# A mixture of experts on one core: all experts for all tokens, or sorted pairs of token and chosen expert

### Which function is being tuned?

```python
xf = x.reshape(-1, 128)                                  # 2048 tokens
ys = _geglu(xf @ Ws1 + bs1) @ Ws2 + bs2                  # shared, 2 x 256 wide
logits = (xf @ Wr + br) / TAU
top_val, top_idx = jax.lax.top_k(logits, 2)
top_w = jax.nn.softmax(top_val, axis=-1)
w = jnp.einsum('nke,nk->ne', jax.nn.one_hot(top_idx, 12), top_w)
h = jnp.einsum('nd,edh->enh', xf, We1) + be1[:, None, :] # 2 x 384 wide
yE = jnp.einsum('enh,ehd->end', _geglu(h), We2) + be2[:, None, :]
yr = jnp.einsum('end,ne->nd', yE, w)
return ys + yr                                           # x + tanh(g_ffn[1]) * this
```

### What does the change do?

The top two experts of each token give 4096 pairs of token and expert. The kernel counts the pairs of each expert with products with ones, gives each pair a slot so that each expert begins on a multiple of 128, and builds with one-hot products the list of the tokens of each of 43 tiles of 128 slots. GpSimd gathers a tile's rows from a copy of the normed tokens in HBM by an indexed transfer; TensorE turns them; up and down products run for that tile alone, with the weights of its expert chosen by a register; an indexed transfer puts the results into a buffer in HBM in the order of tokens (spare slots go to rows behind it). At the end both results of each token are read back, weighted and added. The shared expert still runs on four blocks of 512 tokens, put between the tiles at 8, 16, 24 and 32. ScalarE scales the expert weights itself, in place of GpSimd, and all of them are split before the first tile. The semaphores of the four layer norms become one set. Slots that are not used, and unused tiles, are computed like the others.

```diff
-AHEAD = 4
+TILES = (2 * NB * S + NE * (P - 1)) // P
+ROWS = 2 * NB * S + TILES * P
+XRING = 6
+YRING = 4
+SHARED_AT = (8, 16, 24, 32)
...
-        "e_wr": [D, NE], "e_br": [P, NE], "e_b1": [P, NE, 2 * RC], "e_bs1": [P, 2 * SC], "e_b2": [NE, D],
+        "e_wr": [D, NE], "e_br": [P, NE], "e_b1": [P, NE, 2 * RC], "e_bs1": [P, 2 * SC], "e_b2": [P, NE, D],
         "e_ws1": [D, 2 * HSH], "e_ws2": [P, SC, D], "e_w1": [D, NE, 2 * HRT], "e_w2": [P, NE, RC, D]})
...
+        tokens = nc.dram_tensor("ex_tokens", (NT * P, D), F32).ap()
+        made = nc.dram_tensor("ex_made", (ROWS, D), F32).ap()
...
+            @block.sync
+            def _(sp):
+                sp.dma_start(tokens.rearrange("(t p) d -> p t d", p=P), xn[:, :, :]).then_inc(tokens_out, 16)
+                for i in range(YRING):
+                    sp.wait_ge(scattered[i], 16 * len(range(i, TILES, YRING)))
+                rows = made[0:2 * NT * P, :].rearrange("(k t p) d -> p k t d", k=2, p=P)
+                for q in range(NBLK):
+                    ts = slice(q * BT, (q + 1) * BT)
+                    for k in range(2):
+                        sp.dma_start(yt[:, k, ts, :], rows[:, k, ts, :]).then_inc(y_in[q], 16)
+                for q in range(NBLK):
+                    ts = slice(q * BT, (q + 1) * BT)
+                    sp.wait_ge(block_done, q + 1)
+                    sp.dma_start(out[:, ts, :], x[:, ts, :]).then_inc(stored, 16)
+                sp.wait_ge(stored, 16 * NBLK)
...
+                    pool.wait_ge(w_scaled, e + 1)
                     pool.tensor_tensor(wl[:, e, :], w1[:, e, :], wh[:, e, :], ALU.subtract).then_inc(w_split, 1)
...
+                def gather(j):
+                    if j >= XRING:
+                        pool.wait_ge(turned, j - XRING + 1)
+                    pool.indirect_dma_start(xs[:, j % XRING, :], None, tokens[:, :],
+                                            bass.IndirectOffsetOnAxis(take[:, j:j + 1], 0)
+                                            ).then_inc(gathered[j % XRING], 16)
+                def scatter(j):
+                    pool.wait_ge(y_kept, y_unit(j) + 1)
+                    pool.indirect_dma_start(made[:, :], bass.IndirectOffsetOnAxis(put[:, j:j + 1], 0),
+                                            ys[:, j % YRING, :], None).then_inc(scattered[j % YRING], 16)
...
+                pool.wait_ge(tokens_out, 16)
+                pool.wait_ge(take_ready, 1)
+                for j in range(XRING):
+                    gather(j)
+                pool.wait_ge(put_ready, 1)
+                for j in range(TILES):
+                    scatter(j)
+                    if j + XRING < TILES:
+                        gather(j + XRING)
...
+                def turn(j):
+                    pe.wait_ge(gathered[j % XRING], 16 * (j // XRING + 1))
+                    if j >= 2:
+                        pe.wait_ge(x_lo, j - 1)
+                    pe.transpose(pt[:, j % 2, 0:P], xs[:, j % XRING, :], ident[:, :]).then_inc(turned, 1)
+                def up(j):
+                    u, e = up_unit(j), which[j]
+                    pe.wait_ge(x_lo, j + 1)
+                    if u >= 2:
+                        pe.wait_ge(up_kept, u - 1)
+                    for bank, half in ((pg, 1), (pa, 0)):
+                        for c in range(RC):
+                            cols = slice(half * HRT + c * P, half * HRT + (c + 1) * P)
+                            acc = bank[:, u % 2, c * P:(c + 1) * P]
+                            hi, lo = wh[:, bass.ds(e, 1), cols], wl[:, bass.ds(e, 1), cols]
+                            pe.matmul(acc, hi, xsh[:, j % 2, :], start=True, stop=False)
+                            pe.matmul(acc, hi, xsl[:, j % 2, :], start=False, stop=False)
+                            ins = pe.matmul(acc, lo, xsh[:, j % 2, :], start=False, stop=True)
+                    ins.then_inc(up_full, 1)
...
+                def down(j):
+                    y, e = y_unit(j), which[j]
+                    pe.wait_ge(up_kept, up_unit(j) + 1)
+                    if y >= 2:
+                        pe.wait_ge(y_kept, y - 1)
+                    for c in range(RC):
+                        ins = pe.matmul(py[:, y % 2, 0:D], hidden[:, j % 2, c, :], w2[:, bass.ds(e, 1), c, :],
+                                        start=(c == 0), stop=(c == RC - 1))
+                    ins.then_inc(y_full, 1)
...
+                pe.wait_ge(chosen_ready, 1)
+                pe.matmul(pa[:, 0, 0:NT * NE], ones[:, :], chosen[:, :, :].rearrange("p t e -> p (t e)"),
+                          start=True, stop=True).then_inc(ranks_full, 1)
+                pe.matmul(pg[:, 0, 0:NT * NE], earlier[:, :], chosen[:, :, :].rearrange("p t e -> p (t e)"),
+                          start=True, stop=False)
+                for t in range(NT - 1):
+                    ins = pe.matmul(pg[:, 0, (t + 1) * NE:NT * NE].rearrange("p (t e) -> p t e", e=NE), ones[:, :],
+                                    chosen[:, t:t + 1, :].to_broadcast([P, NT - 1 - t, NE]),
+                                    start=False, stop=(t == NT - 2))
+                ins.then_inc(ranks_full, 1)
+                for k in range(2):
+                    pe.wait_ge(onehots, k + 1)
+                    for t in range(NT):
+                        ins = pe.matmul(py[:, 0, 0:TILES], in_lane[:, k, t, :], in_tile[:, k, t, :],
+                                        start=(k == 0 and t == 0), stop=(k == 1 and t == NT - 1))
+                ins.then_inc(map_full, 1)
+                pe.wait_ge(expert_ready, 1)
+                which = [pe.value_load(expert[0:1, j:j + 1], min_val=0, max_val=NE - 1) for j in range(2)]
+                pe.wait_ge(w_split, NE)
+                turn(0)
+                turn(1)
+                up(0)
+                pe.wait_ge(put_ready, 1)
+                for j in range(TILES):
+                    if j + 2 < TILES:
+                        which.append(pe.value_load(expert[0:1, j + 2:j + 3], min_val=0, max_val=NE - 1))
+                        turn(j + 2)
+                    if j + 1 < TILES:
+                        up(j + 1)
+                    if j + 1 in SHARED_AT:
+                        for c in range(SC):
+                            up_shared(SHARED_AT.index(j + 1), c)
+                    down(j)
+                    if j in SHARED_AT:
+                        down_shared(SHARED_AT.index(j))
...
+                def rows_hi(j):
+                    act.wait_ge(turned, j + 1)
+                    if j >= 2:
+                        act.wait_ge(up_full, up_unit(j - 2) + 1)
+                    act.activation(xsh[:, j % 2, :], pt[:, j % 2, 0:P], ACT.Copy, scale=SPLIT).then_inc(x_hi, 1)
+                def gelu(j):
+                    u, e = up_unit(j), which[j]
+                    act.wait_ge(up_full, u + 1)
+                    for c in range(RC):
+                        cols = slice(c * P, (c + 1) * P)
+                        ins = act.activation(gl[:, u % 2, cols], pg[:, u % 2, cols], ACT.Gelu,
+                                             bias=b1[:, bass.ds(e, 1), RC + c], scale=UNSPLIT)
+                    ins.then_inc(gelu_done, 1)
...
+                for e in range(NE):
+                    act.activation(wh[:, e, :], w1[:, e, :], ACT.Copy, scale=SPLIT).then_inc(w_hi, 1)
+                    act.wait_ge(w_hi, e + 1)
+                    act.activation(w1[:, e, :], w1[:, e, :], ACT.Copy, scale=SPLIT).then_inc(w_scaled, 1)
...
+                dve.tensor_tensor(chosen[:, :, :], best[:, 0, :, :], best[:, 1, :, :], ALU.add).then_inc(chosen_ready, 1)
+                dve.tensor_tensor(gap[:, :], top[:, 1, :], top[:, 0, :], ALU.subtract).then_inc(gap_ready, 1)
+                dve.wait_ge(ranks_full, 1)
+                c.step(dve.tensor_reduce(count[:, :], pa[:, 0, 0:NT * NE].rearrange("p (t e) -> p e t", t=NT),
+                                         AX_X, ALU.add))
...
+                dve.wait_ge(ranks_full, 2)
+                c.step(dve.scalar_tensor_tensor(place[:, :, :], begin[:, None, :].to_broadcast([P, NT, NE]), float(P),
+                                                pg[:, 0, 0:NT * NE].rearrange("p (t e) -> p t e", t=NT),
+                                                ALU.mult, ALU.add))
...
+                for k in range(2):
+                    c.step(dve.tensor_tensor(is_tile[:, k, :, :], mark[:, k, :, None].to_broadcast([P, NT, TILES]),
+                                             marks[:, None, :].to_broadcast([P, NT, TILES]), ALU.is_equal))
+                    c.step(dve.tensor_tensor(in_tile[:, k, :, :], is_tile[:, k, :, :],
+                                             token[:, k, :, None].to_broadcast([P, NT, TILES]), ALU.mult))
+                    dve.tensor_tensor(in_lane[:, k, :, :], lane[:, k, :, None].to_broadcast([P, NT, P]),
+                                      lanes[:, None, :].to_broadcast([P, NT, P]), ALU.is_equal).then_inc(onehots, 1)
...
```

(187 more changed lines are left out.)

268 lines of the change are left out of this document (116 added, 152 removed).

### What did one profiled run look like?

The page is one execution under the profiler, slowest core; times in us unless marked ns, Lnnn a source line. Parts: engine busy times, 40 slices in busy tenths (PEclk is TensorE's granted clock), DMA queues, the critical chain, the costliest instruction groups (busy, mean ns, idle before and its releaser), DMA issues. The chain is left out here.

```text
span 3348.7 us, 60043 instructions
## 1 busy us (share of the span) xinstructions
PE 3066.8 (92%) x17960; PEld 1655.1 (49%) x17960; DVE 2454.3 (73%) x5080; ACT 1917.3 (57%) x3435; POOL 335.8 (10%) x378
## 2 busy tenths in 40 slices
PE   3799999999999999998898876999999999969998
PEld 2255554555455555554676662434443344346666
DVE  4789888888888888855555555888788788754444
ACT  1177776767677777797343332666566566643222
POOL 1101001020101010000111111000000000040000
PEclk7599999999999999998899986999999999979999
DMA  3100000000000000000000002000000000000000
GB/s 102 36 2 9 8 0 16 0 17 0 16 1 17 1 8 1 0 1 0 1 1 1 1 6 108 8 9 3 8 9 9 4 8 2 1 1 1 1 0 13
DMA packets 7279, 35.80 MB, mean 11 GB/s; under 512 B 2139, under 2 KB 2504, under 8 KB 5817
## 3 DMA queue, kind: packets, MB, share of 16 engines
q1 hardware_dynamic: 7034, 32.75, 2.8%
HBM read 31.63 MB, written 1.05 MB: 10 GB/s over the span
## 5 line engine op out<-in xcount | busy, mean ns | idle before, releaser
L586 ACT ACTIVATE wa_prob<-wa_banks,wa_lift 128x512 f32<-128x512 f32 (+1 forms) x832 | 576.6, 693 | 286.9 <-DVE wa_prob_lo L660 192.9
L660 DVE TENSOR_TENSOR wa_prob_lo<-wa_prob,wa_prob_hi 128x512 f16<-128x512 f32 (+1 forms) x832 | 625.0, 753 | 99.6 <-ACT wa_prob_hi L586 98.7
L586 ACT ACTIVATE wa_prob_hi<-wa_banks,wa_lift 128x512 f16<-128x512 f32 (+1 forms) x832 | 577.2, 694 | 0.0
L1665 DVE TENSOR_REDUCE na_mx<-na_helper 128x1 f32<-128x401 f32 x1024 | 533.4, 568 | 50.3 <-PE na_helper L1451 36.2
L621 DVE TENSOR_REDUCE wa_mx<-wa_banks 128x401 f32 (+1 forms) x896 | 489.8, 570 | 73.1 <-PE wa_banks L439 71.4
L1601 ACT ACTIVATE na_prob<-na_scores 128x512 f32<-128x512 f32 (+1 forms) x832 | 443.3, 601 | 82.1 <-PE na_scores L1511 78.1
L1451 PE MATMUL na_helper<-na_k,na_q 128*128 128x401 f16 x1024 | 332.9, 342 | 6.5 <-DVE na_qc L1639 1.8
L457 PE MATMUL wa_banks<-wa_q_hi,wa_ctx_hi 97*128 (+3 forms) x832 | 320.0, 385 | 11.3 <-DMA wa_q_hi<-wa_shift 5.4
L467 PE MATMUL wa_pacc<-wa_prob_lo,wa_rows_hi 128*97 128x512 f16 (+1 forms) x832 | 317.2, 381 | 10.1 <-DVE wa_prob_lo L660 10.1
L520 PE MATMUL wa_pacc<-wa_prob_hi,wa_rows_hi 128*97 128x512 f16 (+1 forms) x832 | 319.7, 384 | 0.2
L458 PE MATMUL wa_banks<-wa_q_lo,wa_ctx_hi 96*128 (+3 forms) x832 | 318.4, 383 | 0.0
(11 more groups left out here) (242 smaller groups left out, 4364.2 us busy)
## 6 DMA issues: line engine op xcount, KB each, us to landing
wa_ctx_rows<-ctx_rows SPq DMA_DIRECT2D x8, 630.5 KB, 4.4
wa_ctxT<-ctxT SPq DMA_DIRECT2D x8, 606.6 KB
na_ctxT<-ctxT SPq DMA_DIRECT2D x8, 606.6 KB
ew_e_w<-e_w SPq DMA_DIRECT2D x1, 4608.0 KB
ew_e_w<-e_w SPq DMA_DIRECT2D x1, 2304.0 KB
all_x<-x SPq DMA_DIRECT2D x1, 1024.0 KB, 5.9
rw_r_wq<-r_wq SPq DMA_DIRECT2D x1, 1024.0 KB
rw_r_wk<-r_wk SPq DMA_DIRECT2D x1, 1024.0 KB
```

What stands on the lines that cost most here:

```text
L586: ins = act.activation(out, scores[0:keys(t), score_slot(t, par), :], ACT.Exp, scale=UNSPLIT, bias=lift[0:keys(t), :])
L660: dve.tensor_tensor(prob_lo[ks, prob_slot(t), :], prob[ks, prob_slot(t, WRING), :], prob_hi[ks, prob_slot(t), :], ALU.subtract).then_inc(l ...
L1665: dve.tensor_reduce(mx[:, p % 2, k:k + 1], helper[:, bank, 0:w], AX_X, ALU.max).then_inc(freed, 1)
```

### How fast was the old version?

| what | value |
|---|---|
| median of 3 runs | 3356.76 us (3354.73 to 3357.4) |
| the profiled execution | 3350.36 us, span 3348.7 us |
| PE busy | 3066.8 us (92%) |
| DVE busy | 2454.3 us (73%) |
| ACT busy | 1917.3 us (57%) |
| POOL busy | 335.8 us (10%) |
| first instruction of the expert stage on VectorE | 2952.55 us |
| end of the stage's last addition to x | 3344.1 us |
| span's end, behind the store of x | 3348.7 us |

### What happened to the run time?

Faster: a run takes 5.8% less time than it did.

| what | before | after |
|---|---|---|
| median | 3355.74 us (3350.85 to 3357.4) | 3158.08 us (3153.69 to 3167.73) |
| profiled execution, its span | 3350.36, 3348.7 us | 3160.83, 3159.1 us |
| PE busy | 3066.8 us | 2847.9 us |
| POOL busy | 335.8 us | 395.7 us |
| stage: start to first up product | 2952.55 to 2976.51, 24.0 us | 2955.77 to 3000.66, 44.9 us |

The ratio is 0.9417 (95% interval 0.9399 to 0.9435), 198 us less by the medians. The stage went from 396.2 to 203.3 us in the two traces. Its products account for 227.3 us less, its head for 20.9 and its tail for 13.6 us more. The stage begins 3.2 us later in the trace after, so the two profiled executions are 189.5 us apart. In the traces of all the changed kernels it begins between 2952.1 and 2957.5 us, so a few us between two kernels need not lie in the stage.

A forecast was written before the change was run, and what follows sets the result against it. The prediction took the matmul engine to bound the expert stage. Head 42, tiles 150, shared expert 18 and tail 20 us sum to 230 instead of 391 us, 161 us less: 3195 us, range 3150 to 3265.

The forecast's parts named there:

- TensorE sets the pace before and after: Expert stage: the matmul engine sets the pace, busy for 96.20 of 100 us at full clock before the change.
- A tile takes 3.5 us: Each of 43 tiles, with unpriced indexed transfers and expert-number reading, was taken at 3.5 us, 150 us in all.
- 1.9 to 3.0 us a tile: TensorE's work per tile: up part 1.0 to 2.1 us, down part 0.69 us, transpose 0.23 us.
- the forecast had 168: Tiles and shared expert together: 150 us for the tiles and 18 us for the shared expert.
- its upper end: Upper bound for one 128-column float16 up product: 0.115 us, the float32 down-product instruction spacing, giving 3.0 us a tile.
- the lower end: Lower bound for one 128-column float16 up product: 0.053 us, a quarter of 0.21, giving 1.9 us a tile.
- The routing grows by 18 us to 42 us: Ahead of the tiles: ranks, one-hots, map product and first gather add about 18 us to the 24.
- fit beneath, as said: Weight splits on GpSimd ahead of the tiles, 20.4 us, were said to fit beneath the routing's critical path.
- Reading back, adding and storing take 20 us: Behind the tiles: reading back 2 MB, 32 weighted additions at 0.344 us, then the store, about 20 us.
- The old stage took 391 us, with 339 us of products: Expert stage before: about 391 us, some 24 us routing, 196 + 143 = 339 us matmul, the rest waiting.
- Over 7.3 us a tile it would be slower: GpSimd's indexed transfers or register reads serialise tiles past 7.3 us; about 3390 us at 8 us a tile; slower 0.03.

### Why was the prediction right, and which of its terms was not?

The main cause of the measured outcome is that most of TensorE's products went away, in a stage that TensorE bounds. Computing 12 experts for all tokens and adding ten of them with weight zero took 366.3 us from the first up to the last down product; computing 43 tiles of 128 pairs and the shared expert took 139.0 us. With 20 empty tiles more, and nothing else changed but the longer lists, the kernel took 3220.0 us, 61.9 us more, which shows that the time of the stage follows the number of tiles at about 3 us each.

The prediction was 161 us less; the medians gave 198 us less (3355.7 to 3158.1), the traces 193 us for the stage. Point by point:

- **TensorE sets the pace before and after.** Right, but not as meant. TensorE's records fill 95 to 96% of both, at a granted clock of 1.00. Before, it is its products that set the pace; after, the products of a tile need 1.84 us of the 2.9, and its instruction stream sets the pace.
- **A tile takes 3.5 us.** This is the term that was wrong. The forecast had bounded TensorE's work at 1.9 to 3.0 us a tile and put half a microsecond and more on top, for the two indexed transfers of a tile and for reading the expert's number into a register. A steady tile took 2.9 us, and all tiles and shared blocks 139.0 us where the forecast had 168: 29 us of the 32 us by which the traces beat it. The transfers were not on the path: with plain transfers in place of indexed ones the kernel took 3155.7 us, no different. The reading alone costs little where the stream has time to spare: a kernel with plain transfers and with each tile's expert a constant, so that no address depends on a register, took 3124.7 us, and with the loads of the expert's number put back 3129.0, within the spread. What the loads cost beside the address arithmetic was not tried.
- **What did hold a tile above its work was not named.** The weights' addresses depend on a register, 15 of them a tile. Working them out costs 26.7 us: with plain transfers the kernel took 3155.7 us, and 3129.0 when the arithmetic was taken out and the loads were kept. With neither arithmetic nor loads a steady tile took 1.97 us on average. With constant experts and the indexed transfers it was 3134.4 us, and GpSimd's two transfers, about 2.6 us a tile, became the limit. The edits took the arithmetic off ScalarE and VectorE as well. That TensorE's share is what counts is read from the timeline: three up products of one tile, with no wait for another engine between them, take 0.23 to 0.28 us from start to start of the groups instead of 0.17, and VectorE's result was ready 0.84 us before the down product that reads it. The 2.9 us fell inside the forecast's 1.9 to 3.0 us by luck, as its upper end was the spacing of float32 products and had nothing to do with addresses; the lower end, a quarter of the 512-column spacing, was what TensorE's work took, 0.056 us a product.
- **The routing grows by 18 us to 42 us.** Nearly right: 44.9 us. Without the sort the head was 26.6 us, so the sort is 18 us of it. The splits of all the weights, which now come ahead of the first tile, did fit beneath, as said, but they are not free: see the last section.
- **Reading back, adding and storing take 20 us.** Right: 19.5 us.
- **The old stage took 391 us, with 339 us of products.** The forecast left the store of x, 5 us, out of the old stage and had it in the new one; the stage was 396.2 us. The 196 us of up products go with a spacing of 0.215 us, which the trace has, and not with the 0.21 that the forecast names, which gives 192; the forecast does not use this sum further. With the tiles' 29 us, less 3 us for the head, this makes up the difference to the 193 us of the traces.
- **Over 7.3 us a tile it would be slower.** By the forecast's own terms it is 7.2 us. The condition was far off: a steady tile took 2.9 us, and GpSimd's two transfers, back to back, about 2.6.

The Trainium skill (TensorE: Matmul & The Clock Gate, Back-to-back issue gap) gives 81 ns as the sustained spacing of products with 128 columns and about 56 ns as the isolated one. The traces here show both within one kernel: 0.079 us in steady tiles, 1.35 us for 17 spacings from 3051.90 to 3053.25, and 0.056 us behind products of the shared expert and throughout with constant experts, 0.95 us for 17 spacings. So by measurement 0.056 us is sustained where addresses are constant.

### What carries over to other kernels?

Where an engine bounds a stage, count its instructions before and after and price them by start-to-start spacings at the smaller size. What leaves is worth more than the new head and tail as long as the count falls by several times: here 35 us of head and tail were paid for 227 us of products. When the operands are small, count also what the engine's own stream has to do between them: here addresses that come from a register cost 26.7 us and the indexed transfers nothing that could be measured, and a busy share of 96% does not rule such a cost out. Compare the number of products in equal stretches, or the time of weight loads, instead.

### What was not expected of the hardware?

Three observations were made; the last two are read from one trace and were not tried separately.

The spacing of 128-column float16 products rose from 0.056 to 0.079 us on average when their weights' addresses came from a register. Right behind a block of the shared expert, whose products are long and where TensorE had waited up to 0.8 us, two tiles ran at 0.056 us even with such addresses, so instructions handled in advance seem to hide the cost for a while. That reason is not shown.

VectorE's small operations took several times as long while GpSimd split the weights. In VectorE's timeline of the kernel after, on 128 x 192 elements, the first two ran beside the splits and the last two behind them; the reduction with one input did not slow (0.35 us):

```profile
2964.57 1.29 DVE L2167 TENSOR_TENSOR ex_tied<-ex_logits,ex_top 128x192 f32<-128x192 f32 x1
2965.90 1.68 DVE L2168 TENSOR_TENSOR ex_tied<-ex_tied,ex_order 128x192 f32<-128x192 f32 x1
2967.61 0.35 DVE L2169 TENSOR_REDUCE ex_first<-ex_tied 128x16 f32<-128x192 f32 x1
...
2978.76 0.36 DVE L2181 TENSOR_TENSOR ex_over<-ex_count,ex_marks 128x192 f32<-128x192 f32 x1
...
2980.22 0.35 DVE L2188 SCALAR_TENSOR_TENSOR ex_place<-ex_begin,ex_g 128x192 f32<-128x192 f32 x1
```

Eight operations with two SBUF inputs at 1.29 or 1.68 us instead of 0.36 make about 9 us of the head, an estimate from these rows. The Trainium skill (SBUF — State Buffer, SBUF: two separate sides) describes an exclusive lock on a pair of ports between a GpSimd operation that reads SBUF, as the splits do, and a VectorE operation with two SBUF inputs; the rows agree with it.

The same seems to hold the other way. GpSimd's first indexed transfer, at 2994.36, took 3.22 us beside a VectorE operation of 2.29 us on two SBUF inputs, and the one at 3011.71 took 2.79 us beside another; the usual one took 0.98 us. They ended 1.07 and 0.88 us after the VectorE operation did, which is about their own usual length:

```profile
2994.22 2.29 DVE L2269 SCALAR_TENSOR_TENSOR ex_x_lo<-all_xnT,ex_x_hi 128x2048 f16<-128x2048 f32 x1
2994.36 3.22 POOL L1961 DMA_INDIRECT ex_rows<-ex_tokens,ex_take  x1 [16.72 <-DVE ex_take L2218]
2997.88 0.96 POOL L1961 DMA_INDIRECT ex_rows<-ex_tokens,ex_take  x1 [0.30 <-issue]
...
3011.34 2.28 DVE L2292 TENSOR_TENSOR all_x<-all_x,all_rowvec 128x2048 f32<-128x2048 f32 x1
3011.71 2.79 POOL L1967 DMA_INDIRECT ex_made<-ex_y_rows,ex_put  x1 [0.96 <-DVE ex_y_rows L2256]
```
